# Two gathers of a head's first tile as single-row transfers from SyncE and ScalarE

### What is the reference?

```python
B, N, D = 16, 512, 128; HEADS = 8; TOPK = 16
final_scores, pk_idx = jax.lax.top_k(score, FINAL_TOPK)
final_indices = jnp.take_along_axis(index, pk_idx, axis=-1)
kv_scores = jax.nn.softmax(final_scores, axis=-1)
ind = final_indices + offsets                       # b, n, head, 16
k = jnp.einsum('bnhk,bnhkd->bnhd', kv_scores, keys_table[ind])
v = jnp.einsum('bnhk,bnhkd->bnhd', kv_scores, values_table[ind])
...
attn = jax.nn.softmax(jnp.where(causal, q @ k.T, neg), axis=-1)
out = (attn @ v).reshape(b, n, HEADS * DIM) @ Wo
```

### Which lines change?

Two slots, k = 14 and 15 of tile 0, are filled by single-row transfers in place of one slot, k = 15 of tile 1. GpSimd makes 62 gathers a head and not 63 (64 for the first head, as before). Of the 256 rows SyncE issues 160 (all of k = 14, 32 of k = 15) and ScalarE 96, 32 ahead of each of the copies of tiles 1, 2 and 3. The row numbers reach the registers as byte offsets, which VectorE multiplies out ahead of its transpose.

```diff
-SPT, SPK = 1, TOPK - 1
-SP_RING = GROUPS * SPT + SPK // GROUP
-SP_ROWS = 16 * P
+FAR_T, FAR_K, FAR = 0, TOPK - 2, 2
+FAR_SLOT = TOPK * FAR_T + FAR_K
+FAR_RING = FAR_SLOT // GROUP
+FAR_ROWS = 16 * P
+ROW_BYTES = 4 * 2 * D
+SP_SHARE = [(0, 0), (0, 32), (0, 64), (0, 96), (1, 0)]
+ACT_SHARE = [(1, 32), (1, 64), (1, 96)]
+ACT_BEFORE_COPY = [[], ACT_SHARE[:1], ACT_SHARE[1:2], ACT_SHARE[2:]]
...
+        rows_bytes = rows[:, :, :].bitcast(U8)
+        table_bytes = table.bitcast(U8).rearrange("r c -> (r c)")
...  (SyncE)
-                    at = 32 * q + TOPK * SPT + SPK
-                    _, index = nc.values_load_multi_w_load_instructions(
-                        sp_index[at:at + 1, par, :], engines=[mybir.EngineType.SP], min_val=0,
-                        max_val=NH * NKV - 1,
+                    _, at = nc.values_load_multi_w_load_instructions(
+                        far_at[p0 + i:p0 + i + 1, par, :], engines=[mybir.EngineType.SP], min_val=0,
+                        max_val=(NH * NKV - 1) * ROW_BYTES,
...
                     for r in range(32):
-                        p = 32 * q + r
-                        sp.dma_start(rows[p:p + 1, TOPK * SPT + SPK, :], table[ds(index[r], 1), :])\
-                            .then_inc(sp_row_in, 16)
+                        sp.dma_start(rows_bytes[p0 + r:p0 + r + 1, FAR_SLOT + i, :],
+                                     table_bytes[ds(at[r], ROW_BYTES)].unsqueeze(0)).then_inc(far_row_in[i], 16)
...  (GpSimd)
-                        for k in range(GROUP - 1 if ring == SP_RING and not all_rows else GROUP):
+                        for k in range(GROUP - FAR if ring == FAR_RING and not all_rows else GROUP):
...  (TensorE)
-                    if slot == TOPK * SPT + SPK:
-                        pe.wait_ge(sp_row_in, SP_ROWS * H + 1)
+                    if FAR_SLOT <= slot < FAR_SLOT + FAR:
+                        pe.wait_ge(far_row_in[slot - FAR_SLOT], FAR_ROWS * H + 1)
...  (ScalarE)
+            def fetch_rows(H, par, shares):
+
+                for i, p0 in shares:
+                    if (i, p0) == ACT_SHARE[0]:
+                        act.wait_ge(far_at_ready, H + 1)
+                        act.sem_inc(turn_act, 1)
+                        act.wait_ge(kv_group, GROUPS * (NT * H + FAR_T) + FAR_K // GROUP + 1)
+                        act.sem_inc(turn_act, 1)
+                    _, at = nc.values_load_multi_w_load_instructions(
+                        far_at[p0 + i:p0 + i + 1, par, :], engines=[mybir.EngineType.Activation], min_val=0,
+                        max_val=(NH * NKV - 1) * ROW_BYTES,
...
+                    for r in range(32):
+                        act.dma_start(rows_bytes[p0 + r:p0 + r + 1, FAR_SLOT + i, :],
+                                      table_bytes[ds(at[r], ROW_BYTES)].unsqueeze(0)).then_inc(far_row_in[i], 16)
...
                         if t + 1 < NT:
                             diagonals(H, h % 2, t + 1)
+                        if more:
+                            fetch_rows(H + 1, (h + 1) % 2, ACT_BEFORE_COPY[t])
                         copy_kv(H, h % 2, t)
...  (VectorE)
-                if t == SPT:
+                if t == FAR_T:
-                    dve.wait_ge(row_ready, n + 1)
+                    c = mark(V.tensor_scalar(far_row[:, 0:FAR], row_f[:, FAR_K:FAR_K + FAR], float(ROW_BYTES), None,
+                                             ALU.mult))
+                    after(c)
+                    dve.wait_ge(sp_far_at_used, H + 1)
                     dve.sem_inc(turn_dve, 1)
-                    dve.wait_ge(sp_index_used, H + 1)
-                    V.transpose(sp_index[:, par, :], row_i[:, par, 0:2, :].rearrange("p a b -> p (a b)"))\
-                        .then_inc(sp_index_ready, 1)
+                    dve.wait_ge(act_far_at_used, H + 1)
+                    V.transpose(far_at[:, par, :], far_row[:, :]).then_inc(far_at_ready, 1)
```

More of the change, by code:

```diff
@@ L10 @@
 U32 = mybir.dt.uint32
+U8 = mybir.dt.uint8
 ALU = mybir.AluOpType
@@ L123, in program @@
         row_i = sb("row_i", [P, 2, NT, TOPK], U32)
-        sp_index = sb("sp_index", [P, 2, 2 * TOPK], U32)
+        far_row = sb("far_row", [P, 32], U32)
+        far_at = sb("far_at", [P, 2, 32], U32)
         wexp = sb("wexp", [P, 2, NT, TOPK])
@@ L157, in program @@
         turn_pool, turn_dve, turn_sp = sem("turn_pool"), sem("turn_dve"), sem("turn_sp")
+        turn_act = sem("turn_act")
         graph_weights_in, weights_in = sem("graph_weights_in"), sem("weights_in")
@@ L177, in program @@
         row_ready = sem("row_ready")
-        sp_index_ready, sp_index_used, sp_row_in = sem("sp_index_ready"), sem("sp_index_used"), sem("sp_row_in")
+        far_at_ready = sem("far_at_ready")
+        sp_far_at_used, act_far_at_used = sem("sp_far_at_used"), sem("act_far_at_used")
+        far_row_in = [sem(f"far_row_in{i}") for i in range(FAR)]
         row_in = [sem(f"row_in{i}") for i in range(RING)]
@@ L224, in _ @@
             sp.sem_inc(y_out, 1)
-            sp.sem_inc(sp_row_in, 1)
-            sp.sem_inc(sp_index_used, 3)
+            for i in range(FAR):
+                sp.sem_inc(far_row_in[i], 1)
+            sp.sem_inc(sp_far_at_used, 3)
+            sp.sem_inc(act_far_at_used, 3)
             sp.dma_start(xb[:, :, :], x_v[:, 0:NT, :]).then_inc(x_in, 16)
@@ L247, in store_y, with fetch_rows @@
                 sp.dma_start(out_v[:, ds(NT * b, NT), :], yb[:, :, :]).then_inc(y_out, 16)
[L249 to L253, removed]
+            def fetch_rows(H, par, share):
+                for i, p0 in share:
+                    if (i, p0) == SP_SHARE[0]:
+                        sp.wait_ge(far_at_ready, H + 1)
                         sp.sem_inc(turn_sp, 1)
-                        sp.wait_ge(kv_group, GROUPS * (NT * H + SPT) + SPK // GROUP + 1)
+                        sp.wait_ge(kv_group, GROUPS * (NT * H + FAR_T) + FAR_K // GROUP + 1)
                         sp.sem_inc(turn_sp, 1)
-                    at = 32 * q + TOPK * SPT + SPK
-                    _, index = nc.values_load_multi_w_load_instructions(
-                        sp_index[at:at + 1, par, :], engines=[mybir.EngineType.SP], min_val=0,
-                        max_val=NH * NKV - 1,
+                    _, at = nc.values_load_multi_w_load_instructions(
+                        far_at[p0 + i:p0 + i + 1, par, :], engines=[mybir.EngineType.SP], min_val=0,
+                        max_val=(NH * NKV - 1) * ROW_BYTES,
                         skip_runtime_bounds_check_because="a row number is a head's offset plus two key numbers under 128")
-                    if q == 3:
-                        sp.sem_inc(sp_index_used, 1)
+                    if (i, p0) == SP_SHARE[-1]:
+                        sp.sem_inc(sp_far_at_used, 1)
                     for r in range(32):
-                        p = 32 * q + r
-                        sp.dma_start(rows[p:p + 1, TOPK * SPT + SPK, :], table[ds(index[r], 1), :])\
-                            .then_inc(sp_row_in, 16)
+                        sp.dma_start(rows_bytes[p0 + r:p0 + r + 1, FAR_SLOT + i, :],
+                                     table_bytes[ds(at[r], ROW_BYTES)].unsqueeze(0)).then_inc(far_row_in[i], 16)
             with sp.Fori(0, B - 1) as b:
@@ L272, in _ @@
                 for h in range(NH):
-                    fetch_rows(NH * b + h + 1, (h + 1) % 2, (0, 1, 2))
+                    fetch_rows(NH * b + h + 1, (h + 1) % 2, SP_SHARE[:-1])
                     if h == NH - 1:
                         store_y(b)
-                    fetch_rows(NH * b + h + 1, (h + 1) % 2, (3,))
+                    fetch_rows(NH * b + h + 1, (h + 1) % 2, SP_SHARE[-1:])
             for h in range(NH - 1):
-                fetch_rows(NH * (B - 1) + h + 1, (h + 1) % 2, (0, 1, 2, 3))
+                fetch_rows(NH * (B - 1) + h + 1, (h + 1) % 2, SP_SHARE)
             for t in range(NT):
@@ L448, in combine @@
                         ring = slot // GROUP
-                        if ring == SP_RING:
-                            pe.wait_ge(row_in[ring], 16 * (GROUP - 1) * (H + 1) + 16)
+                        if ring == FAR_RING:
+                            pe.wait_ge(row_in[ring], 16 * (GROUP - FAR) * (H + 1) + 16 * FAR)
                         else:
                             pe.wait_ge(row_in[ring], 16 * GROUP * (H + 1))
-                    if slot == TOPK * SPT + SPK:
-                        pe.wait_ge(sp_row_in, SP_ROWS * H + 1)
+                    if FAR_SLOT <= slot < FAR_SLOT + FAR:
+                        pe.wait_ge(far_row_in[slot - FAR_SLOT], FAR_ROWS * H + 1)
                     last = mm(kv_ps[:, 0:2 * D], diag[:, t % 2, k, :], rows[:, slot, :],
@@ L644, in best_exp @@
                   accum_out=wsum[:, par, t:t + 1]).then_inc(wexp_ready, 1)
+            def fetch_rows(H, par, shares):
[8 more added lines that the diff above has]
+                        max_val=(NH * NKV - 1) * ROW_BYTES,
```

(7 more changed lines are left out.)

### What does the profiler show before the change?

How to read it: one execution, slowest core, us unless ns; L and a number is a source line. 1 busy time by engine, 2 the same in 40 slices (tenths; PEclk the granted TensorE clock), 3 DMA queues, 4 the chain that set the end, 5 groups by cost and what they waited for, 6 DMA issues and landing times.

```text
span 10267.9 us, 163257 instructions
## 1 busy us (share of the span) xinstructions
PE 7364.3 (72%) x29040; PEld 5620.2 (55%) x29040; DVE 5564.4 (54%) x23827; ACT 4097.5 (40%) x12195; POOL 7658.0 (75%) x8075
## 2 busy tenths in 40 slices
PE   6777767777677776767767677676776767777666
PEld 4555555555555555555555555555555555555544
DVE  5555555555555555555555555555555555555543
ACT  3433444344344443434444344443443444334323
POOL 3777777777777777777777777777777777777777
PEclk8888889888888888988888888898888888888888
DMA  2334333333333333343333333333333333333333
GB/s 77 107 107 114 107 113 108 107 113 107 113 108 108 112 107 114 108 113 107 107 113 108 114 107 107 114 108 113 107 107 113 108 113 107 107 114 108 108 107 102
DMA packets 447971, 1114.81 MB, mean 109 GB/s; under 512 B 146851, under 2 KB 180003, under 8 KB 446532
## 3 DMA queue, kind: packets, MB, share of 16 engines
q0 software_dynamic: 387120, 1057.61, 36.2%
q1 hardware_dynamic: 59796, 46.36, 1.6%
HBM read 1099.19 MB, written 4.19 MB: 107 GB/s over the span
## 4 chain that ended last, share of the span: by engine, by line
POOL 67%; issue 23%; PE 5%; DVE 3%; POOLq 1%; ACT 1%; DMA 0%; SPq 0%; DVEq 0%; ACTq 0%
POOL rows L309 67%; PE bank L455 2%; PE bank L468 0%; PE bank L395 0%; DMA rows<-table,row_i 0%; PE bank L385 0%; PE bank L397 0%; POOLq L306 0%; PE bank L366 0%; DVE pick L960 0%; DVE pick L963 0%; DVE row_f L966 0%; PE bank L427 0%; PE bank L437 0%; PE bank L471 0%
## 5 line engine op out<-in xcount | busy, mean ns | idle before, releaser
L309 POOL DMA_INDIRECT rows<-table,row_i x8065 | 7656.7, 949 | 2591.7 <-issue 2448.7
L455 PE MATMUL bank<-rows,diag 128*128 128x256 f32 x16384 | 4501.7, 440 | 1612.6 <-DMA rows<-table,row_i 1605.2
L455 PEld LDWEIGHTS bank<-rows,diag 128*128 128x128 f32 x16384 | 3655.7, 226 | 2425.4 <-issue 1616.3
L652 ACT ACTIVATE diag<-ident,wgt 128x128 f32<-128x128 f32 x8192 | 2441.3, 389 | 3.4 <-DVE wgt L981 3.4
L658 ACT ACTIVATE kv<-bank 128x256 f32<-128x256 f32 x512 | 195.6, 382 | 4451.7 <-PE bank L455 4451.7
L918 DVE MAX8 half<-bank 128x8 f32<-128x128 f32 x1024 | 255.8, 290 | 2007.7 <-PE bank L437 1994.5
L960 DVE TENSOR_TENSOR pick<-bank,pos 128x864 f32<-128x864 f32 x512 | 541.4, 1057 | 17.6
L963 DVE TENSOR_TENSOR pick<-pick,bank 128x864 f32<-128x864 f32 x512 | 539.4, 1054 | 17.7
L966 DVE TENSOR_REDUCE row_f<-pick 128x16 f32<-128x864 f32 x512 | 539.1, 1053 | 17.7
L468 PE MATMUL bank<-kT,qT 128*128 128x128 f32 (+3 forms) x1024 | 424.7, 500 | 172.3 <-DVE kT L999 172.3
L665 ACT ACTIVATE prob<-bank,nrow 128x128 f32<-128x128 f32 (+3 forms) x512 | 269.8, 527 | 648.5 <-DVE nrow L987 648.5
(11 more groups left out here) (132 smaller groups left out, 7944.5 us busy)
## 6 DMA issues: line engine op xcount, KB each, us to landing
rows<-table SPq DMA_DIRECT2D x16256, 1.0 KB
rows<-table,row_i POOLq DMA_INDIRECT x8065
adj_sb<-adjT SPq DMA_DIRECT2D x16, 1024.0 KB, 6.1
xb<-x_in SPq DMA_DIRECT2D x16, 256.0 KB, 6.6
out<-yb SPq DMA_DIRECT2D x15, 256.0 KB, 2.8
w_sb<-w SPq DMA_DIRECT2D x2, 1024.0 KB
rows<-wpkT SPq DMA_DIRECT2D x1, 512.0 KB
rows<-keysT SPq DMA_DIRECT2D x1, 512.0 KB
```

The costliest lines, as they stand in the source:

```text
L309: pool.indirect_dma_start(rows[:, GROUP * ring + k, :], None, table, bass.IndirectOffsetOnAxis(ap=row_i[:, par, t, GROUP * g + k:GROUP * g ...
L455: last = mm(kv_ps[:, 0:2 * D], diag[:, t % 2, k, :], rows[:, slot, :], start=(k == 0), stop=(k == TOPK - 1))
L652: last = A(diag[:, t % 2, k, :], ident[:, :], ACT.Copy, scale=wgt[:, par, t, k:k + 1])
```

### How long did it take before?

| | |
|---|---|
| time, median of 3 | 10,268.94 us (10,268.53 to 10,269.13) |
| the profiled execution | 10,269.66 us, its span 10,267.9 us |
| busy: TensorE, VectorE, ScalarE, GpSimd | 7,364.3, 5,564.4, 4,097.5, 7,658.0 us |
| chain that ended last | GpSimd 67%, issue 23%, TensorE 5%, VectorE 3% |
| transfers | 1,114.81 MB, mean 109 GB/s |

### What happened to the run time?

Change in run time: -1.5%.

The changed kernel took 10,111.8 us (10,110.6 to 10,116.8, 4 runs) beside 10,269.0 us before: a ratio of 0.9847, interval 0.9835 to 0.9859, 157 us less. Beside the experiments, on a chip where the kernel before took 10,293.5 us, it took 10,133.3 us, 0.9845 (0.9829 to 0.9862).

The account below looks back on a forecast made before the run. GpSimd was taken as the bound before, ScalarE after: 40 us of issuing less 4 overlapped and 33 idle leaves 3 us a head, 380 us more or 10,650 us, lowered to 10,600 us for longer waits; range 10,105 to 11,050.

Parts of the forecast that it names:

- what sets the pace and what the gather is worth: GpSimd sets the pace; one gather of 1.25 us fewer in each of 127 heads would save 159 us.
- the other side: ScalarE's 35 us of issuing fit its idle time, only GpSimd's missing gather shows: 10,110 us; chance of faster 0.35.
- the price of issuing: On the issuing queues: 0.33 us a row, 2.8 us per load of 32 registers; ScalarE gets 40 us a head.
- SyncE fits: SyncE's five blocks of rows take about 67 us of the 79 us available in a head.
- some 4 us of issuing overlap: On ScalarE, some 4 us a head of issuing run beside diagonals that are already queued.
- ScalarE becomes the pace: 3 us a head of ScalarE's issuing do not fit, giving 83 us a head, 380 us more in all.
- 33 us of idle time: ScalarE's idle time a head before copies, 35 us less about 2 before the first copy, taken as room for issuing.
- 0.58 for slower: The chance given to a slower kernel, beside 0.35 for faster and 0.07 for within 0.2%.

### Why was the prediction wrong?

**The main cause of the outcome.** The kernel became 157 us faster because GpSimd, which set the pace, makes one gather fewer in each of 127 heads, 1.25 us each or 159 us, and because nothing takes its place: of the 37.8 us a head that ScalarE now spends on issuing transfers, 8.6 run beside its own queued work and the rest fits into time in which it was idle. With one gather put back and ScalarE's transfers gone the kernel took 0.9999 of the time before; with only ScalarE's 96 transfers left out it took 0.9839, no less than the full change (0.9845).

**Right: what sets the pace and what the gather is worth.** The forecast took GpSimd as the bound of the kernel before and 159 us as the gain if it stayed so. That is what was measured; the time that the forecast named for the other side, 10,110 us, is the time of the kernel.

**Nearly right: the price of issuing.** The forecast estimated 0.33 us a row in place of 0.40 us, 2.8 us for a load of 32 registers, and with them 40 us for ScalarE's three blocks in a head. ScalarE took 0.32 us a row and 2.15 us for a load, and 37.8 us a head with all gaps. The 2.8 us came from the difference of two stretches of SyncE's queue; the loads themselves took 2.23 us (median) in the trace before. SyncE fits, as forecast: with two more gathers off GpSimd and ScalarE's rows left out, its 160 rows a head did not hold the kernel at 0.9534.

**Wrong: "some 4 us of issuing overlap", and so "ScalarE becomes the pace".** This is the step that failed. The forecast subtracted 4 us of overlap and 33 us of idle time from 40 us and found 3 us a head too many, which it turned into 380 us more. In the trace of the changed kernel 8.6 of the 37.8 us are hidden, not 4: the register loads run while the diagonals, an exponential or a table load are still being worked off, and some transfers too. With ScalarE's queue made to wait for its own work ahead of each block, 1.4 us stayed hidden and the kernel took 1.0694 of the time before, 6.9 us a head above the changed kernel. So the overlap decides the sign. The idle time ahead of the three copies was sized well, 32.6 us before the change beside the forecast's 33.

**Also off: how much idle time could be used.** By the forecast's own sum with the measured terms, 37.8 - 8.6 - 32.6 leaves 3.4 us of slack a head. With two gathers fewer on GpSimd (60 a head) the time fell only to 0.9759, 88 us below the changed kernel or 0.7 us a head, while with ScalarE's rows left out as well it fell to 0.9534. So the loop through ScalarE was 0.7 us shorter than GpSimd's 78 us, not 3.4, and by the same sum only 29.9 us of idle time were usable. The idle time isn't one pool: after the change 534 us of it ahead of these three copies, 4.2 us a head, still end with TensorE, and 388 us of that stand in the last copies of 25 heads, some 15 us each. Why the other heads can't use it isn't shown.

This error and the price worked against each other, 3.1 us of idle time too many against 2.2 us of issuing. An estimate from these numbers: with the forecast's 4 us of overlap in place of 8.6 us, and all else as measured, 4.6 - 0.7 = 3.9 us a head would not fit, some 500 us, which is 10,600 us. By this estimate the overlap alone accounts for the miss; that the other two errors nearly cancel is luck. The same working gives 8.6 - 1.4 - 0.7 = 6.5 us a head for the kernel with the waits put in, where 6.9 us were measured.

**The lesson in the size of the range.** The margin was 3 us of 80, the difference of terms of 33 and 40 us, each known to a few microseconds; 0.58 for slower was too much for a sum of that kind, and the most likely time lay on the side that the overlap ruled out.

### What carries over to other kernels?

Idle time of an in-order engine can be filled with transfers from its own queue, and the cost to set against it is not the whole issuing time: what needs only the queue, such as register loads, runs beside operations queued ahead of it. So put such work behind a batch of operations, never behind a wait for them. Nor is all the idle time usable: here 32.6 us a head, counted as one pool, were worth 29.9 us. And when a change moves the chain of waits to another engine while the time moves by exactly the old engine's saving, suspect two loops that are nearly tied: take one more step off the old one to see what slack is left before planning the next change.

### What did the runs show of the hardware that was not expected?

A load of 32 registers held ScalarE's queue for 2.15 us without stopping its operations: it began 1.5 us into a 4.8 us run of 16 diagonals, and the diagonals kept their spacing of about 0.3 us.

A transfer of one 1 KB row held the queue for 215 ns on ScalarE and 225 ns on SyncE (medians). The two issuing together did each other little harm in the stretches read: SyncE issued 31 rows in 9.79 us while ScalarE issued none (0.32 us each), and 28 in 9.23 us around ScalarE's own (0.33 us). Over the whole trace a block of 32 rows on SyncE took 10.38 us where ScalarE issued none in it (138 blocks) and 10.46 us where ScalarE issued 24 or more (206 blocks). Rows given by byte offset came at 0.32 us where rows given by number had come at 0.40 us, but in a kernel whose pace was GpSimd's that was worth nothing (0.9999).
